# Square roots moved from ScalarE to a power on GpSimd, exponents from a hyperbolic tangent

## The edit

The square roots leave ScalarE. GpSimd adds epsilon to the variance and raises the sum to the power -0.5, so that VectorE neither adds nor takes a reciprocal. GpSimd does this in its own order of work: the first and third norm's roots behind the gathers of slot 6, the second norm's behind those of slot 0, and its routing scatters now stand behind the gathers of slot 7. The routing's exponent becomes a hyperbolic tangent t of half the argument on ScalarE, and VectorE computes (1 + t) / (1 - t) in three small operations.

```diff
     def statistics(self, d, k, p):
...
-        d.bn_aggr(self.mv[:, k, 0, :], self.stats[:, k, 0, :]).then_inc(self.stat[k], 1)
-        own.n += 1
-        own.link(d.bn_aggr(self.mv[:, k, 1, :], self.stats[:, k, 1, :]))
-        d.tensor_scalar(self.rs[:, k, :], self.mv[:, k, :, 1], LN_EPS, None, ALU.add).then_inc(self.var[k], 1)
+        for c in range(2):
+            d.bn_aggr(self.mv[:, k, c, :], self.stats[:, k, c, :]).then_inc(self.var[k], 1)
     def normalise(self, d, k, p):
...
-        d.wait_ge(self.root[k], p + 1)
-        own.link(d.reciprocal(self.rs[:, k, :], self.rs[:, k, :]))
+        d.wait_ge(self.root[k], p * 2 + 2)
     def residual(self, d, p, c, out=None):
...
-            d.wait_ge(self.root[1], p + 1)
-            own.link(d.reciprocal(self.rs[:, 1, :], self.rs[:, 1, :]))
+            d.wait_ge(self.root[1], p * 2 + 2)
+    def inverse_root(self, g, k, p, tiles=2):
+        rs = self.rs[:, k, 0:tiles]
+        g.wait_ge(self.var[k], p * 2 + tiles)
+        g.sem_inc(self.idle, 1)
+        g.tensor_scalar(rs, self.mv[:, k, 0:tiles, 1], LN_EPS, None, ALU.add).then_inc(self.root[k], 1)
+        g.wait_ge(self.root[k], p * 2 + 1)
+        g.sem_inc(self.idle, 1)
+        g.tensor_tensor(rs, rs, self.minus_half[:, 0:tiles], ALU.pow).then_inc(self.root[k], 1)
     # Routing, VectorE
-        d.wait_ge(self.exped, n + 1)
+        d.wait_ge(self.half_tanh, n + 1)
+        own.link(d.tensor_scalar(left, probs, -1.0, 1.0, ALU.mult, ALU.add))
+        own.link(d.reciprocal(left, left))
+        own.link(d.scalar_tensor_tensor(out=probs, in0=probs, scalar=1.0, in1=left, op0=ALU.add, op1=ALU.mult))
     # Routing, ScalarE
-        a.activation(self.probs..., self.shown..., ACT.Exp).then_inc(self.exped, 1)
+        a.activation(self.probs..., self.shown..., ACT.Tanh, scale=0.5).then_inc(self.half_tanh, 1)
     # GpSimd's slot in the loop
             def slot(i, r, k):
+                if real(i + RING):
+                    fetches(i)
+                if k in (-2, 6):
+                    of = (i + 2) // RQ
+                    if of < NR:
+                        pairs.inverse_root(g, 0, of)
+                    if 3 <= of < NR:
+                        pairs.inverse_root(g, 2, of - 3)
+                if k == 0 and r >= 1:
+                    pairs.inverse_root(g, 1, r - 1)
+                if k == 1 and r + 1 == NR:
+                    pairs.inverse_root(g, 2, r - 2)
                 if k == 7 and r >= 4:
                     route.scatter(g, r - 4)
     # ScalarE's side work in the loop
-                if at == (0, True):
-                    pairs.sqrt(a, 0, r)
-                    if r >= 1:
-                        pairs.sqrt(a, 1, r - 1)
-                    if routed:
-                        pairs.sqrt(a, 2, r - 3)
-                    if r >= 4:
-                        route.exponents(a, r - 4)
-                if at == (3, True) and not first:
-                    pairs.sqrt(a, 2, r - 2)
+                if at == (0, True) and r >= 4:
+                    route.exponents(a, r - 4)
     # ScalarE after the loop
-                pairs.sqrt(a, 1, n + 1)
-                for c in (n, n + 1):
-                    pairs.sqrt(a, 2, c)
-                a.activation(route.warm[:, :], pairs.eps[:, :], ACT.Exp)
```

More of the change, by code:

```diff
@@ L592, in __init__ @@
         self.head_rows, self.head_cols = b("head_rows", [P, KB, SIDE]), b("head_cols", [P, 2, KB, P])
-        self.eps = b("eps", [P, 1])
+        self.eps, self.minus_half = b("eps", [P, 1]), b("minus_half", [P, 2])
         self.weights_in, self.static_ready, self.biased, self.kv_masked, self.m_ready, self.prepared = (sem("w_" + name) for name in self.SIGNALS)
@@ L617, in masks_vector @@
         d.memset(self.eps[:, :], ATT_EPS).then_inc(self.static_ready, 1)
+        d.memset(self.minus_half[:, :], -0.5).then_inc(self.static_ready, 1)
         for c in range(2):
@@ L625, in bias_tensor @@
     def bias_tensor(self, t, bank):
-        t.wait_ge(self.static_ready, 6)
+        t.wait_ge(self.static_ready, 7)
         for m in range(2 * KB):
@@ L669 @@
                "xa_in xb_ready agg_copied wo_done xc_ready hn_ready kept trh_done ht_ready gate_done logit_done "
-               "var1 var2 var3 root1 root2 root3 stat1 stat2 stat3 norm1 norm3 stt_own").split()
+               "var1 var2 var3 root1 root2 root3 stat1 stat2 stat3 stt_own").split()
     def __init__(self, nc, b, v, bank, logit_rows, copies):
@@ L675, in __init__ @@
         self.w, self.m, self.w1, self.w2, self.wo, self.gw = w, w.m, w.w1, w.w2, w.wo, w.gw
-        self.k_blocks, self.head_cols, self.h_bias, self.g2, self.g_bias, self.eps = w.k_blocks, w.head_cols, w.h_bias, w.g2, w.g_bias, w.eps
+        self.k_blocks, self.head_cols, self.h_bias, self.g2, self.g_bias, self.eps, self.minus_half = w.k_blocks, w.head_cols, w.h_bias, w.g2, w.g_bias, w.eps, w.minus_half
         self.z, self.qz = b("z", [P, P]), b("qz", [P, KB, 2, P])
@@ L689, in __init__ @@
          self.var1, self.var2, self.var3, self.root1, self.root2, self.root3, self.stat1, self.stat2,
-         self.stat3, self.norm1, self.norm3, self.stt_own) = v["pair_signals"]
+         self.stat3, self.stt_own) = v["pair_signals"]
         self.idle, self.out_sent = v["idle"], v["out_sent"]
         self.var, self.root = (self.var1, self.var2, self.var3), (self.root1, self.root2, self.root3)
-        self.stat, self.norm = (self.stat1, self.stat2, self.stat3), (self.norm1, None, self.norm3)
+        self.stat = (self.stat1, self.stat2, self.stat3)
     def den_matmul(self, t, p):
@@ L818, in agg_copy @@
          .then_inc(self.agg_copied, 1)
-    def sqrt(self, a, k, p):
-        a.wait_ge(self.var[k], p + 1)
-        a.activation(self.rs[:, k, :], self.rs[:, k, :], ACT.Sqrt).then_inc(self.root[k], 1)
     def keep(self, a, c):
@@ L850, in statistics @@
         rows, taken = ((self.rows, self.m_taken), (self.o, self.o_taken), (self.xc, self.xc_ready))[k]
-        own = Own(d, self.stat[k], 0, 4, p)
+        own = Own(d, self.stat[k], 0, 2, p)
         d.wait_ge(taken, p + 1)
@@ L856, in statistics @@
         own.rest(self.idle)
-        d.bn_aggr(self.mv[:, k, 0, :], self.stats[:, k, 0, :]).then_inc(self.stat[k], 1)
-        own.n += 1
-        own.link(d.bn_aggr(self.mv[:, k, 1, :], self.stats[:, k, 1, :]))
-        d.tensor_scalar(self.rs[:, k, :], self.mv[:, k, :, 1], LN_EPS, None, ALU.add).then_inc(self.var[k], 1)
+        for c in range(2):
+            d.bn_aggr(self.mv[:, k, c, :], self.stats[:, k, c, :]).then_inc(self.var[k], 1)
     def normalise(self, d, k, p):
         src, dst = (self.rows, self.rows) if k == 0 else (self.xc, self.normed(p))
-        own = Own(d, self.norm[k], 0, 1, p)
-        d.wait_ge(self.root[k], p + 1)
-        own.link(d.reciprocal(self.rs[:, k, :], self.rs[:, k, :]))
+        d.wait_ge(self.root[k], p * 2 + 2)
         if k and self.copies:
@@ L877, in residual @@
     def residual(self, d, p, c, out=None):
-        own = Own(d, self.stt_own, c * 2, 3, p)
+        own = Own(d, self.stt_own, c, 2, p)
         if c == 0:
-            d.wait_ge(self.root[1], p + 1)
-            own.link(d.reciprocal(self.rs[:, 1, :], self.rs[:, 1, :]))
+            d.wait_ge(self.root[1], p * 2 + 2)
         own.link(d.scalar_tensor_tensor(out=self.o[:, c, :], in0=self.o[:, c, :], scalar=self.mv[:, 1, c, 0:1], in1=self.g2[:, :],
@@ L918 @@
 class Routing:
-    SIGNALS = "own shifted exped hot_ready place_done put_ready moved".split()
+    SIGNALS = "own shifted half_tanh hot_ready place_done put_ready moved".split()
     BATCHES = [(2 * n, 2 * n + 2) for n in range(NR - 4)] + [(2 * NR - 8, 2 * NR - 4), (2 * NR - 4, REAL_TILES)]
@@ L938, in __init__ @@
         self.pos, self.off = b("pos", [P, self.WIDEST]), b("off", [P, self.WIDEST])
-        self.put, self.warm = b("put", [P, TILES], i32), b("warm", [P, 1])
-        self.own, self.shifted, self.exped, self.hot_ready, self.place_done, self.put_ready, self.moved = (sem("r_" + name) for name in self.SIGNALS)
+        self.put = b("put", [P, TILES], i32)
+        self.own, self.shifted, self.half_tanh, self.hot_ready, self.place_done, self.put_ready, self.moved = (sem("r_" + name) for name in self.SIGNALS)
     def constants(self, g, done):
@@ L957, in batch_links @@
         lo, hi = self.BATCHES[n]
-        return 1 + 10 + (hi - lo - 1) + 1 + 4 + 1
+        return 1 + 13 + (hi - lo - 1) + 1 + 4 + 1
     def widen(self, a, w):
@@ L974, in choose @@
         shown, probs = self.shown[:, 0:w, :], self.probs[:, 0:w, :]
-        best, sums = self.best[:, 0:w], self.sums[:, 0:w]
-        d.wait_ge(self.exped, n + 1)
+        best, sums, left = self.best[:, 0:w], self.sums[:, 0:w], self.place[:, 0:w, :]
+        d.wait_ge(self.half_tanh, n + 1)
+        own.link(d.tensor_scalar(left, probs, -1.0, 1.0, ALU.mult, ALU.add))
+        own.link(d.reciprocal(left, left))
+        own.link(d.scalar_tensor_tensor(out=probs, in0=probs, scalar=1.0, in1=left, op0=ALU.add, op1=ALU.mult))
```

(26 more changed lines are left out.)

## The program it belongs to

```python
def _layernorm(x, g, b):                       # in the mixer, twice; without g, b before the experts
    mu = jnp.mean(x, axis=-1, keepdims=True)
    var = jnp.mean(jnp.square(x - mu), axis=-1, keepdims=True)
    return (x - mu) * jax.lax.rsqrt(var + LN_EPS) * g + b
...
msg = _layernorm(msg, g1, b1)
h = jnp.concatenate([x, msg], axis=-1) @ W1
h = jax.nn.relu(h) @ W2
msg = _layernorm(h, g2, b2)
...
logits = x @ gate_w + gate_b
probs = jax.nn.softmax(logits, axis=-1)
idx = jnp.argmax(probs, axis=-1)
prb = jnp.take_along_axis(probs, idx[:, None], axis=1)[:, 0]
```

## Where the time went without the edit

| | before |
|---|---|
| median of 3 runs | 1243.03 us (1242.99 to 1243.61) |
| the profiled execution, its own time | 1243.65 us |
| its span | 1241.6 us |
| granted TensorE clock, mean | 0.959 of full speed |
| busy: PE, DVE, ACT, POOL | 87%, 70%, 47%, 54% |
| chain that ended last: PE, DVE, ACT, POOL | 48%, 19%, 11%, 0% |

### Profiler output for the unedited kernel

How to read it: one execution, slowest core, us unless ns; L and a number is a source line. 1 busy time by engine, 2 the same in 40 slices (tenths; PEclk the granted TensorE clock), 3 DMA queues, 4 the chain that set the end, 5 groups by cost and what they waited for, 6 DMA issues and landing times.

```text
span 1241.6 us, 18544 instructions
## 1 busy us (share of the span) xinstructions
PE 1081.4 (87%) x5432; PEld 667.3 (54%) x5432; DVE 867.9 (70%) x2553; ACT 587.2 (47%) x1431; POOL 664.9 (54%) x591
## 2 busy tenths in 40 slices
PE   5999958988988898979797979797978469999996
PEld 3777734545545454546464635453635336666664
DVE  4877737787887878787878797979786504454544
ACT  2454346565665656564646565656564222222220
POOL 2344445676666757777777676868683102222222
PEclk9999979999999999999999999999998679999998
DMA  9674356676766756766666666666663412243420
GB/s 270 222 246 154 137 158 176 192 215 197 206 200 193 212 168 194 206 196 194 191 208 181 207 185 195 179 202 182 197 191 114 133 39 90 90 107 98 131 73 1
DMA packets 134511, 208.88 MB, mean 168 GB/s; under 512 B 33352, under 2 KB 87116, under 8 KB 134400
## 3 DMA queue, kind: packets, MB, share of 16 engines
q0 software_dynamic: 38960, 112.32, 31.1%
q1 hardware_dynamic: 95440, 95.27, 24.8%
HBM read 177.80 MB, written 33.80 MB: 170 GB/s over the span
## 4 chain that ended last, share of the span: by engine, by line
PE 48%; DVE 19%; ACT 11%; issue 5%; DVEq 1%; DMA 1%; POOL 0%; SPq 0%; POOLq 0%; ACTq 0%
PE bank L2151 9%; PE bank L2161 8%; PE bank L740 8%; PE bank L1207 7%; DVE arena L1467 6%; PE bank L1224 6%; ACT f_dkv L1359 4%; DVE arena L1473 3%; PE bank L1206 3%; ACT f_give L1351 2%; PE bank L719 2%; DVE f_spare L1467 2%; PE bank L749 1%; PE bank L1215 1%; ACT L1359 1%
## 5 line engine op out<-in xcount | busy, mean ns | idle before, releaser
L1171 POOL DMA_INDIRECT arena<-kv_table,f_idx x336 | 423.4, 1260 | 187.4 <-issue 95.5
L1359 ACT ACTIVATE f_dkv<-bank 128x512 f32<-128x512 f32 x416 | 224.8, 595 | 112.1 <-PE bank L1207 111.9
L1467 DVE TENSOR_TENSOR arena<-arena,f_dkv 128x2048 f32<-128x2048 f32 x84 | 191.8, 2283 | 58.0 <-ACT f_dkv L1359 43.6
L1207 PE MATMUL bank<-w_side,f_attr 64*128 64x512 f32 x832 | 216.4, 595 | 0.0
L2081 POOL DMA_INDIRECT out_rows<-x_ans,x_target x32 | 50.0, 1563 | 193.8 <-DVEq L2117 188.4
L1224 PE MATMUL bank<-arena,f_give 128*64 128x256 f32 x672 | 118.7, 426 | 10.0 <-DVE f_agg_turned L1461 10.0
L1171 POOL DMA_INDIRECT f_spare<-kv_table,f_idx x80 | 104.2, 1303 | 39.0 <-issue 22.5
L1473 DVE CUSTOM_DVE_ANT_0 arena<-bank,arena 128x256 f32<-128x256 f32 x336 | 122.5, 421 | 2.9
L1351 ACT ACTIVATE f_give<-f_give,f_gate 128x64 f32<-128x64 f32 x416 | 110.2, 345 | 21.9 <-DVE f_gate L1451 21.9
L2161 PE MATMUL bank<-arena,x_mid 128*128 128x256 f32 (+2 forms) x528 | 113.0, 373 | 0.0
L2151 PE MATMUL bank<-x_cols,arena 128*128 128x489 f32 x256 | 109.1, 585 | 0.7 <-ACT x_cols L2124 0.7
(11 more groups left out here) (237 smaller groups left out, 1789.1 us busy)
## 6 DMA issues: line engine op xcount, KB each, us to landing
arena<-in_e_w SPq DMA_DIRECT2D x16, 1024.0 KB, 5.8
f_attr<-in_attr_pair SPq DMA_DIRECT2D x52, 256.0 KB
f_row<-short_rows SPq DMA_DIRECT2D x52, 252.0 KB
f_window<-parts_table SPq DMA_DIRECT2D x104, 63.0 KB
kv_table<-n_kv SPq DMA_DIRECT2D x25, 256.0 KB, 2.0
arena<-kv_table,f_idx POOLq DMA_INDIRECT x336, 4.1
parts_table<-n_parts SPq DMA_DIRECT2D x25, 192.0 KB, 1.9
slots<-n_zeros SPq DMA_DIRECT2D x16, 258.0 KB, 3.7
```

Of the source, the lines that this page charges most:

```text
L1171: g.indirect_dma_start(kv(q)[:, j, :], None, kv_table, bass.IndirectOffsetOnAxis(ap=idx[:, (q // 2) % IDS, at:at + 1], axis=0)).then_inc(r ...
L1207: nc.tensor.matmul(out_, attr[part, (n // 2) % 2, at:at + P], w[part, :], start=False, stop=True).then_inc(proj_done, 1)
L1359: a.activation(dkv[:, (n % 2) * QUAD + j, :], banks[PROJ_BANKS[j]][:, :], ACT.Silu).then_inc(silu_done, 1)
L1467: d.tensor_tensor(here, here, dkv[:, (n % 2) * QUAD:(n % 2 + 1) * QUAD, :], ALU.mult).then_inc(mul_done, 1)
```

## Expected

VectorE was taken to bind around the burst, TensorE at the routing's new links. Per round 1.15 + 0.6 - 0.6 = 1.15 us, over 12 rounds 14 us: 1243 - 14 = 1229 us, 8 chances in 10 for 1217 to 1245 us.

## Measured

New time over old: 0.9949, so faster.

| | before | after |
|---|---|---|
| median | 1243.18 us (10 runs) | 1236.51 us (10 runs, 1231.41 to 1240.73) |
| ratio to before, 95% interval | | 0.9949 (0.9938 to 0.9960) |
| the profiled execution's span | 1241.6 us | 1234.4 us |
| busy: PE, DVE, ACT, POOL | 87, 70, 47, 54% | 88, 70, 43, 58% |
| chain that ended last: PE, DVE, ACT, POOL | 48, 19, 11, 0% | 44, 13, 3, 14% |

The account below looks back on a forecast made before the run.

Parts of the forecast that it names:

- third term: In GpSimd's queue each loop round: the first root waits behind a gather, stalling VectorE 0.6 us; later gathers give nothing back.
- The terms for ScalarE and VectorE: Per loop round: 1.15 us from VectorE's idle wait for the gate, 0.6 us from dropped reciprocals and epsilon additions.
- the burst of 4.7 us: ScalarE's three table loads, square roots and exponent in each loop round: removing them is worth about 1.15 us, not 4.7.
- The rival of a long power: GpSimd power 3 us each, gathers slip: each round loses 1.7 us, about 1262 us; slower by over 0.2% had chance 0.19.
- the forecast of no change: Behind the loop: the exponent's table load of 1.28 us leaves the chain, six new links of 0.2 us return it.

## Afterwards

### Why the direction was right and the gain half of what was forecast

- **Main cause.** The kernel gained 6.5 us and not 14 because the roots on GpSimd stand in the same queue as the gathers of edge rows, and this queue became the limit of the loop. With the roots left off GpSimd altogether (and the root itself left out) the kernel took 1219.07 us; with the same additions and powers issued there into a tile that nobody reads it took 1238.74 us. So 19.7 us of the 24 us that the change could bring went into GpSimd's queue. The Trainium skill, GPSIMD Engine Reference, section "When to use GPSIMD", says that a pair of this engine's cores generates the descriptors of every DMA issued through it. The trace agrees in so far as every gather keeps the engine busy: 416 of them in the changed kernel, 1.29 us on average, 0.95 by the median.
- **What failed in the prediction** is its third term. It said that GpSimd idles some microseconds in each round, so that its later gathers give nothing back, and priced all of GpSimd at 0.6 us in each of 12 rounds, 7 us, for VectorE's wait for the first root. That stall is there (0.53 us in the round that was read), but with all such waits taken away the kernel was no faster (1238.74 us). The roots in the queue cost 19.7 us in its place. What was left out is that much of the idle time was GpSimd's waits for freed buffers (96.7 us in the loop), which shrink as the other engines get faster: without the table loads and without roots on GpSimd they were 65.8 us already, and with the roots issued there but read by nobody 15.1 us. In a round of 61 us (eight quads of 512 edges) the gathers and scatters take about 45 us of busy time, each with a gap of 0.3 us, some 56 us together; the roots add some 3.2 us, and the change at the same time asks for a shorter round. In the changed kernel the slack fell to 26.0 us, and VectorE's waits for gathered rows rose from 7.6 to 43.2 us.
- **Part of GpSimd's busy time is itself waiting.** Before the change 76 of the 416 gathers took more than 1.5 us, up to 3.05 us, where the median is 0.95. Every one of the 76 began during VectorE's large product (128x2048, 2.28 us) and ended 0.81 or 0.82 us behind it. Together they held GpSimd 129 us longer than 76 gathers of the median would. The prediction timed the first root behind one of them, of 2.90 us, and did not ask what made it long. No run took this waiting away.
- **Where it was lost** is uneven. VectorE makes one large product per quad. At the 100th of 104 the changed kernel led by 15.0 us (904.07 against 919.08); the last four quads gave 5.6 us back, with one wait of 5.40 us for the very last gather. That 15.0 is close to the 14 that were summed is luck: without the roots on GpSimd the lead there was 26.8 us, where the sum without its third term has 21, and the queue had already taken 11.8 of it. The kernel without roots kept its lead over the last four quads (26.6 us at the last).
- **The terms for ScalarE and VectorE were sound, if low.** The prediction took 1.15 us a round for the gate that waits behind the table loads and 0.6 us for small VectorE work, 1.75 us in all, 21 us over 12 rounds. VectorE's waits for the gate fell from 29.6 to 3.7 us, and the run without roots on GpSimd gained 24 us with one more VectorE operation per norm than the changed kernel has. The two terms were not run apart. That the burst of 4.7 us is not worth its length was right too.
- **What a switch costs.** The Trainium skill, ScalarE: Activation LUTs, section "What ACT_TABLE_LOAD costs", gives 1283 ns for the load and a drain of about 1380 ns, 2.66 us in total. The load's length agrees: 1283 ns. The drain is not seen here: before the change the last root ended at 545.91 and the exponent began at 547.22, 1.31 us for the whole switch. The measurement decides; by an estimate from that page's 2.66 us the three switches of a round would have been an 8 us burst.
- **The rival of a long power** (3 us each, GpSimd's roots late and the gathers slipping, 1262 us; its 1.7 us a round over 12 rounds add up to 1263) did not occur: the power of two columns took 0.72 us by its median. Only three of 39 took 2.5 us, and those ran while VectorE's large product did. A multiplication in its place made the kernel 4.2 us faster, with intervals that touch. But the half of the rival that the sum left out, gathers that slip, is what happened with the short power: three more powers a round that nobody reads, 28.3 us of GpSimd's time in all, took the kernel to 1258.16 us, 21.7 us more.
- **The tangent** had no part in the gain that the runs can tell: with the exponential back on ScalarE, and its table loads with it, the kernel took 1235.49 us, the same within the intervals.
- **Behind the loop** the forecast of no change held nearly: the load of the exponent's table left the chain, while links for the tangent and a root by way of GpSimd came in, and the lead went from 9.5 us at the last quad's product to 7.2 us of span. The parts of these 2.3 us were not run apart.
- **Not tried:** another place for the roots in GpSimd's queue, above all in the last round, and the tangent without roots on GpSimd. The change also moved the scatters behind a quad's gathers; the run that gained 24 us has them there too, so the move is not what ate the gain, and its own worth is open.

### What to carry to other kernels

An engine that issues the gathers is not free because it shows idle time: ask what the idle time waits for, and whether the change itself will shrink it. Before work is moved there, add its length with its waits to the queue and compare it with the round that you hope for, not with the one you have. Small operations that nobody waits for still cost there: 0.35 us of the kernel for each microsecond of the roots, and 0.77 for each of the 28.3 us added on top.

### What the runs showed of the hardware

- A power of two columns on GpSimd took 0.72 us (median), an addition beside it 0.23 us, a multiplication in the power's place 0.19 us, and the second of two dependent operations started 0.18 us behind the first. A 128x256 product took 0.76 us.
- GpSimd's work can be held until VectorE's product of two 128x2048 tiles is over: in the kernel before, all 76 gathers over 1.5 us ended 0.81 or 0.82 us after the product, where the median gather takes 0.95 us in all. The 47 gathers that had begun before the product and were still running at its start took 1.12 us at most. In the changed kernel the three long powers (2.54 to 2.55 us) ended 0.58 us after it, and with the multiplication in their place the five long ones (2.01 to 2.03 us) ended about 0.05 us after it.
- SiLU and the hyperbolic tangent followed each other in the loop without a table load between them, while the exponential brought two loads of 1.28 us at each use.
